# A Mamba block and a mixture of experts on eight cores: KEEP from 6 to 0, no products of zeros ahead of the first expert layer

## The chip, the cores and the metric

One Trainium2 chip, eight cores. Each core takes one of the eight batches of x (512 tokens of 128 features) with all the weights; the cores don't exchange anything. The time is the device time of one execution in microseconds (us), of the slowest core.

## What is computed

```python
x = x + _layernorm(attn(_layernorm(x), ...))      # attn: the Mamba block below, plus its input
x = x + _layernorm(ffn(_layernorm(x), ...))       # ffn: 8 experts, the best 2 of each token

# the Mamba block, on xn = layernorm(x) * g + b
xi, z = split(xn @ W_in)                          # 256 inner channels each
xc = silu(causal_conv4(xi) + conv_b)
dt_lo, Bm, Cm = split(xc @ W_xp)                  # 8, 16 and 16 columns
delta = softplus(dt_lo @ W_dt + dt_bias)
h = h * exp(delta_t * A) + (delta_t * u_t) * B_t  # 256 channels x 16 states, 512 steps
y_t = sum_n(h * C_t)
out = ((y + xc * D_skip) * silu(z)) @ W_out + x

# the experts, for e in range(8)
h = relu(x @ W1[e] + b1[e]); y = h @ W2[e] + b2[e]
final += y * router_weight[:, e]                  # zero but for the token's best two
```

All arithmetic is on 32-bit floats.

## The kernel before, in words

A core works on its 512 tokens in four chunks of 128 (c = 0 to 3). The instructions of each engine stand in an order written out by hand: the tables TENSOR, SCALAR, VECTOR and GPSIMD (lines 30 to 110) give each step of an engine its place, and a loop at the end of each engine's function issues what is due at place 0, 1, 2 and so on. Semaphores tie the engines together.

Ahead of the tables' loops come the layer norm of x, the input projection with the convolution, and the x projection that gives dt, B and C. Then, chunk by chunk, for pairs of states i = 8c + p (p = 0 to 7):

- PE, `fill_drive(i)` (L849): spreads B of two states over a bank of PSUM (three banks, `vb`), once DVE has scanned pair i - 3.
- DVE, `drive(i)` (L1117): multiplies the bank by delta * u; `add_carry(i)` (L1131) adds what the chunk before left; `scan(i)` (L1143) runs the recurrence along the tokens.
- ACT, `decay(j)` (L624): exp(delta * A) of one state, two instructions.
- POOL, `multiply_c(i)` (L509) and for some pairs `add_pair(i)` (L516): the scanned states times C.
- PE, `sum_states(i)` (L872): adds the products up in `ypsum`, by transposing matmuls; `skip(c)` (L859) begins this sum with xc * D_skip.

When a chunk's eight pairs are summed, it goes through the output turn: DVE `gate(c)` (L1151), PE `turn_y(c)` (L886), ACT `turn_y(c)` (L644), PE `project_out(c)` (L894, L896), then the two layer norms on DVE and ACT up to `experts_input(c)` on DVE (L1166), which writes `xf`. PE turns `xf` (`turn_f`, L901) and multiplies it with the router (`router`, L905); DVE, POOL and ACT make the routing weights. The experts of the chunk follow: PE `layer1` (L937) into two banks `hpsum`, ACT `relu` (L672), PE `layer2` (L954), DVE `add_expert` (L1198). These steps of chunk c are woven with the scans of chunk c + 1. Those of the last chunk have PE nearly to themselves.

Between the output projection of chunk 0 (place 30 of TENSOR) and the turn of its `xf` (place 42) stand the places `'keep': [32, 33, 34, 36, 37, 38, 39, 40, 41, 47, 48, 49]`, with the fills of pairs at 31, 35 and 46 around them. The loop (L997 to L1002) takes the k-th of these places for k below KEEP, and issues there a product of `ident` with 256 columns of `idle`, a tile that DVE set to zero at the start (L1027). The product goes to `hpsum[0]`, and nothing reads it:

```python
def keep_busy():
    pe.matmul(hpsum[0][:, 0:DI], ident[:, :], idle[:, 0:DI], start=True, stop=True)
```

A matmul of 32-bit floats with separate weights is two MATMUL instructions in the trace (so 6 calls are x12), a transposing one is one.

Of the kernel before, what the change touches and what calls it, by code (L numbers as in the profile page):

```python
# [20 lines left out]
RS_COL = 384  # L21
DRIVEN = [[0, 0, 0, 0, 0, 0, 0, 0], [0, 0, 0, 0, 0, 0, 0, 0]]
JOINT = 4
KEEP = 6
PAIRED = [[0, 0, 0, 0, 0, 0, 0, 0],
# [87 lines left out]
def due(places, at):  # L113
    return [k for k, place in enumerate(places) if place == at]
# [6 lines left out]
def mamba_moe_kernel(nc, x, ln_g, ln_b, W_in, conv_w, conv_b, W_xp, W_dt, dt_bias, A_log, D_skip,  # L121
# [23 lines left out]
    with ctx:  # L145
# [580 lines left out]
        def _(pe):  # L726
# [6 lines left out]
            def keep_busy():  # L733
                pe.matmul(hpsum[0][:, 0:DI], ident[:, :], idle[:, 0:DI], start=True, stop=True)  # L734
# [247 lines left out]
            for at in steps(TENSOR):  # L982
# [14 lines left out]
                for k in due(TENSOR["keep"], at):  # L997
                    if k == 0 and KEEP > 0:
                        pe.wait_ge(gz_ready, 2)
                        pe.wait_ge(idle_zeroed, 1)  # L1000
                    if k < KEEP:
                        keep_busy()  # L1002
# [292 lines left out]
```

## Time and profile before

| | us |
|---|---|
| time, median of 3 runs (lowest to highest) | 126.08 (125.53 to 126.13) |
| time of the profiled execution | 126.35 |
| its span, slowest core (6) | 124.5 |
| spans of the eight cores | 122.9 to 124.5 |
| mean granted clock of TensorE, by core | 0.956 to 0.981 |
| PE busy | 110.0 |
| ACT busy | 97.7 |
| DVE busy | 95.0 |
| POOL busy | 77.7 |

The span goes from the first to the last instruction of a core; the time holds 1.85 us more, around it. Engines: PE is the matrix engine (TensorE), PEld its weight loads, DVE the vector, ACT the scalar and POOL the GpSimd engine, SP issues most DMAs. The granted clock is the share of TensorE's full clock that the chip's throttle passes: 1.00 is 2.4 GHz, 0.50 is 1.2 GHz. L734 is line 734 of the kernel.

### The profile page before, as it was taken

The numbers are of one execution on the slowest core, as the hardware profiler recorded it, in microseconds if no ns is written. First come the engines' busy times: TensorE is split into PE (matmuls) and PEld (weight loads), VectorE is DVE, ScalarE is ACT, GpSimd is POOL, SyncE is SP. The second block draws the span as 40 slices with busy tenths as digits, with TensorE's granted clock in tenths as the row PEclk, the third lists the DMA queues.
The fourth block names the chain that finished last, engine by engine and source line by source line (L and its number), as shares of the span: only waits on it lengthen the run. The fifth ranks groups of instructions, "written<-read, shape, count | busy, mean of one in ns | idle before, by whom it ended". The sixth has DMA issues, their size and how long they took to land.

```text
span 124.5 us, 2614 instructions; the slowest of 8 cores (122.9 to 124.5 us)
## 1 busy us (share of the span) xinstructions
PE 110.0 (88%) x792; PEld 99.7 (80%) x792; DVE 95.0 (76%) x245; ACT 97.7 (78%) x335; POOL 77.7 (62%) x129
## 2 busy tenths in 40 slices
PE   5387999799488998989999999999998999999960
PEld 5175846665366897989999999999997999999960
DVE  3557689998967999999999998999998554313451
ACT  2576899995986999999999789979995348749721
POOL 5014939969598589999999899586976001630000
PEclk9999999999655799999999999999999999999999
DMA  3540198700499999803600000000000000000200
GB/s 84 133 149 0 14 173 271 268 1 8 88 268 232 315 228 309 252 7 95 242 0 11 0 0 0 0 5 0 0 0 5 0 0 5 0 5 0 63 0 21
DMA packets 6685, 10.12 MB, mean 81 GB/s; under 512 B 1560, under 2 KB 3216, under 8 KB 6672
## 3 DMA queue, kind: packets, MB, share of 16 engines
q1 hardware_dynamic: 6252, 9.83, 28.6%
q10 hardware_dynamic: 420, 0.14, 0.4%
q8 instruction: 6, 0.10, 0.3%
q14 instruction: 7, 0.06, 0.1%
HBM read 9.67 MB, written 0.29 MB: 80 GB/s over the span
## 4 chain that ended last, share of the span: by engine, by line
PE 69%; DVE 12%; ACT 5%; POOL 4%; issue 3%; DMA 3%; ACTq 1%; DVEq 0%; POOLq 0%
PE opsum L954 19%; PE hpsum L937 17%; PE ypsum L872 8%; DVE hst L1143 5%; PE hpsum L734 3%; PE ypsum L954 3%; PE vb L937 3%; DMA rows<-in_L_attn_ln_b 3%; POOL pring L509 3%; PE vb L849 3%; PE work L789 2%; ACT decays L624 2%; PE work L896 2%; DVE vb L1117 1%; PE work L894 1%
## 5 line engine op out<-in xcount | busy, mean ns | idle before, releaser
L509 POOL TENSOR_TENSOR pring<-hst,cb 128x512 f32<-128x512 f32 x32 | 40.7, 1276 | 6.7 <-DVE hst L1143 6.1
L624 ACT ACTIVATE decays<-delta,Amat 128x127 f32<-128x127 f32 x128 | 39.9, 394 | 0.0
L1143 DVE TENSOR_TENSOR_SCAN hst<-decays,vb 128x512 f32<-128x512 f32 x32 | 38.2, 1210 | 0.9 <-ACT decays L624 0.8
L672 ACT ACTIVATE hb<-hpsum,late_cols 128x128 f32<-128x128 f32 x112 | 32.3, 368 | 4.0 <-PE hpsum L937 3.7
L954 PE MATMUL opsum<-w,hb 128*128 128x128 f32 x224 | 31.4, 277 | 0.5 <-DVE acc L1198 0.5
L937 PE MATMUL hpsum<-xft,w 128*128 128x128 f32 x224 | 30.3, 276 | 0.0
L954 PEld LDWEIGHTS opsum<-w,hb 128*128 128x128 f32 x224 | 28.0, 192 | 1.0 <-DVE acc L1198 0.9
L937 PEld LDWEIGHTS hpsum<-xft,w 128*128 128x128 f32 x224 | 27.7, 192 | 0.0
L1117 DVE TENSOR_TENSOR vb<-du,vb 128x512 f32<-128x512 f32 x32 | 21.1, 681 | 0.2 <-PE vb L849 0.2
L872 PE MATMUL ypsum<-ident,pring 128*128 128x128 f32 x104 | 17.0, 292 | 1.1 <-POOL pring L509 0.6
L872 PEld LDWEIGHTS ypsum<-ident,pring 128*128 128x128 f32 x104 | 13.3, 151 | 2.3 <-POOL pring L509 0.9
L1198 DVE SCALAR_TENSOR_TENSOR acc<-opsum,wr,acc 128x128 f32<-128x128 f32 x28 | 9.7, 348 | 7.0 <-PE opsum L954 4.1
L849 PE MATMUL vb<-xd,pick 128*128 128x256 f32 x32 | 12.5, 412 | 2.7 <-DVE hst L1143 2.2
L849 PEld LDWEIGHTS vb<-xd,pick 128*128 128x128 f32 x32 | 6.5, 214 | 5.0 <-DVE hst L1143 3.4
L516 POOL TENSOR_TENSOR pring<-pring 128x256 f32<-128x256 f32 x12 | 8.8, 730 | 0.7
L470 POOL TENSOR_SCALAR ex<-lg,mx 128x8 f32<-128x8 f32 x4 | 1.3, 316 | 11.2 <-DVE mx L1175 11.2
L762 PE MATMUL hpsum<-xnT,wconv 128*128 128x384 f32 x16 | 7.1, 575 | 0.0
L422 POOL TENSOR_TENSOR wconv<-win,conv_raw 128x128 f32<-128x128 f32 x8 | 4.0, 536 | 3.2 <-DVE xn L1051 3.2
L731 PE MATMUL vb<-ident 128*128 128x64 f32 x18 | 4.6, 430 | 1.5 <-POOL ident L397 1.5
L440 POOL TENSOR_SCALAR dskip<-xc,late_cols 128x128 f32<-128x128 f32 x8 | 4.8, 611 | 1.2 <-ACT xc L579 1.2
L731 PEld LDWEIGHTS vb<-ident 128*128 128x128 f32 x18 | 4.1, 325 | 1.8 <-POOL ident L397 1.5
L672 ACT ACTIVATE hb<-vb,late_cols 128x128 f32<-128x128 f32 x16 | 4.7, 380 | 0.1
(139 smaller groups left out, 151.0 us busy)
## 6 DMA issues: line engine op xcount, KB each, us to landing
cb<-c_dram SPq DMA_DIRECT2D x6, 512.0 KB, 6.5
w<-in_L_ffn_W SPq DMA_DIRECT2D x2, 1024.0 KB, 9.8
cb<-c_dram SPq DMA_DIRECT2D x4, 256.0 KB, 6.3
conv_raw<-in_L_attn_conv_w SPq DMA_DIRECT2D x1, 512.0 KB, 4.3
out_x<-xo SPq DMA_DIRECT2D x4, 64.0 KB, 1.6
xs<-in_L_attn_x SPq DMA_DIRECT2D x1, 192.0 KB, 4.0
win<-in_L_attn_W_in ACTq DMA_DIRECT2D x1, 128.0 KB, 2.9
wz<-in_L_attn_W_in SPq DMA_DIRECT2D x1, 128.0 KB, 4.3
```

The lines of the kernel that those rows point to most:

```text
L509: pool.tensor_tensor(pring[:, i % RP, :, :, :], hst[:, 2 * p:2 * p + 2, :, :], cb[:, c % CBUF, 2 * p:2 * p + 2, :].unsqueeze(2).broadcast_ ...
L516: pool.tensor_tensor(pring[:, i % RP, 0, :, :], pring[:, i % RP, 0, :, :], pring[:, i % RP, 1, :, :], ALU.add).then_inc(p_ready, 1)
L624: act.activation(decays[:, slot(c), n, h, 1:P], delta[:, h, c * P + 1:(c + 1) * P], ACT.Exp, scale=Amat[:, h, n:n + 1]).then_inc(exp_done, 1)
L672: last = act.activation(hb[:, i % HID, f, :], hidden_bank(c, e)[:, f * P:(f + 1) * P], ACT.Relu, bias=late_cols[:, B1C + u:B1C + u + 1])
L731: pe.matmul(bank[:, 0:P // 2], ident[:, :], ident[:, 0:P // 2], start=True, stop=True)
L849: pe.matmul(vb_flat[i % VB][:, DI:2 * DI], pick[:, p:p + 1].broadcast_to([XR, P]), xd[:, :, span(c)], start=True, stop=True).then_inc(b_fi ...
L872: last = pe.matmul(ypsum[:, h * P:(h + 1) * P], pring[:, i % RP, s, h, :], ident[:, :], is_transpose=True, start=False, stop=(p == NP - 1 ...
L937: last = pe.matmul(hidden_bank(c, e)[:, f * P:(f + 1) * P], w1[:, e, f * P:(f + 1) * P], xft[:, c, :], start=(f == 0), stop=(f == FC - 1), ...
L954: last = pe.matmul(bank[:, 0:D], hb[:, i % HID, f, :], w2[:, e, f, :], start=(f == 0), stop=(f == FC - 1), skip_group_check=True)
L1117: dve.tensor_tensor(v, du[:, :, span(c)].unsqueeze(1).broadcast_to([P, 2, NH, P]), spread.unsqueeze(2).broadcast_to([P, 2, NH, P]), ALU.mu ...
L1143: dve.tensor_tensor_scan(hst[:, 2 * p:2 * p + 2, :, :].rearrange("p s h t -> p (s h t)"), decays[:, slot(c), 2 * p:2 * p + 2, :, :].rearra ...
L1198: dve.scalar_tensor_tensor(out=acc[:, c, :], in0=expert_bank(c, e)[:, 0:D], scalar=wr[:, c, e:e + 1], in1=acc[:, c, :], op0=ALU.mult, op1= ...
```

## The change

One constant that the order's loop reads is set from 6 to 0. The branch at L998 is then false, so the two waits of PE ahead of the first product (for the second gate's silu, and for the zeroed tile) are not issued either. The memset of `idle` on DVE stays.

```diff
 JOINT = 4
-KEEP = 6
+KEEP = 0
 PAIRED = [[0, 0, 0, 0, 0, 0, 0, 0],
...
                 for k in due(TENSOR["keep"], at):
                     if k == 0 and KEEP > 0:
                         pe.wait_ge(gz_ready, 2)
                         pe.wait_ge(idle_zeroed, 1)
                     if k < KEEP:
                         keep_busy()
```

PE's order from the output projection of chunk 0 (L894, L896) to the turn of its `xf` (L901), as the difference of the two kernels (one row is one call or several alike; `vb` is the drive bank, `hpsum` the bank of the products of zeros):

```order
 L894 MATMUL work<-xh,ident 128x128
 L896 MATMUL work<-wout,yg 128x128 x2
-L849 MATMUL vb<-xd,pick 128x256
-L734 MATMUL hpsum<-idle,ident 128x256 x3
-L849 MATMUL vb<-xd,pick 128x256
-L734 MATMUL hpsum<-idle,ident 128x256 x3
+L849 MATMUL vb<-xd,pick 128x256 x2
 L901 MATMUL work<-ident,xf 128x128
 L859 MATMUL ypsum<-ident,dskip 128x128 x2
```

The two groups of three products are gone, the two fills stand side by side, and nothing else moves; DVE, ACT, POOL and SP have the same rows as before.

PE's order from there on, in the changed kernel (the router L905, the first expert layer L937 on the turned input `xft`, the fills L849 that DVE's drives need, the sums L872), where the order before has the same rows:

```order
L859 MATMUL ypsum<-ident,dskip 128x128 x2
L872 MATMUL ypsum<-ident,pring 128x128 x2
L905 MATMUL work<-wrt,xft 128x8
L849 MATMUL vb<-xd,pick 128x256
L937 MATMUL hpsum<-xft,w 128x128 x4
L849 MATMUL vb<-xd,pick 128x256
L872 MATMUL ypsum<-ident,pring 128x128 x4
L937 MATMUL hpsum<-xft,w 128x128 x8
L872 MATMUL ypsum<-ident,pring 128x128 x6
L849 MATMUL vb<-xd,pick 128x256 x2
```

None of these rows moved against another. The second L849 row here is the fill for the second of two drives that DVE runs one behind the other.

## Rows read from the trace of the kernel before

**Rows 1.** The page: its head, and the busy time of PE.
```profile
span 124.5 us, 2614 instructions; the slowest of 8 cores (122.9 to 124.5 us)
PE 110.0 (88%) x792; PEld 99.7 (80%) x792; DVE 95.0 (76%) x245; ACT 97.7 (78%) x335; POOL 77.7 (62%) x129
```

**Rows 2.** Stretches of core 6: length, busy us of PE, PEld, DVE, ACT, POOL, PEclk, DMA.
```profile
44.00:49.00 5.00, 5.00 (x44) 4.70 (x41) 4.89 (x13) 4.72 (x19) 4.44 (x11) 1.00 1.01 261
...
57.00:75.00 18.00, 18.00 (x162) 17.92 (x160) 17.48 (x44) 16.73 (x65) 16.99 (x26) 1.00 0.17 60
...
91.00:96.50 5.50, 5.01 (x46) 4.77 (x45) 4.66 (x10) 4.05 (x15) 3.62 (x3) 1.00 0.01 3
96.50:120.50 24.00, 23.84 (x213) 23.61 (x211) 9.63 (x41) 14.66 (x59) 3.70 (x12) 1.00 0.03 10
```

**Rows 3.** Timeline of PE, core 6: start, us, engine, line, what, idle before and releaser.
```profile
33.71 2.76 PE L872 MATMUL ypsum<-ident,pring 128*128 128x128 f32 x12
37.08 0.66 PE L886 MATMUL work<-ident,ygt 128*128 128x128 f32 x2 [0.61 <-DVE ygt L1151]
38.30 0.76 PE L894 MATMUL work<-xh,ident 128*128 128x128 f32 x2 [0.56 <-ACT yg L644]
...
39.93 2.55 PE L734 MATMUL hpsum<-idle,ident 128*128 128x256 f32 x6
...
42.44 1.46 PE L734 MATMUL hpsum<-idle,ident 128*128 128x256 f32 x6
43.74 0.27 PE L901 MATMUL work<-ident,xf 128*128 128x128 f32 x1
...
44.85 1.05 PE L937 MATMUL hpsum<-xft,w 128*128 128x128 f32 x8
45.66 0.37 PE L849 MATMUL vb<-xd,pick 128*128 128x256 f32 x1
...
49.61 0.38 PE L849 MATMUL vb<-xd,pick 128*128 128x256 f32 x1 [0.51 <-DVE hst L1143]
...
53.30 0.44 PE L872 MATMUL ypsum<-ident,pring 128*128 128x128 f32 x2 [0.41 <-POOL pring L516]
```

**Rows 4.** Stretches of half a us of core 6, where the clock changes.
```profile
31.50:32.00 0.50, 0.41 (x2) 0.20 (x2) 0.50 (x1) 0.50 (x2) 0.00 (x0) 0.90 0.00 0
...
42.00:42.50 0.50, 0.50 (x4) 0.41 (x3) 0.50 (x1) 0.47 (x4) 0.00 (x0) 0.86 1.15 356
```

**Rows 5.** The line of the products of zeros, core 6: durations in ns, first and last start.
```profile
L734 PE MATMUL hpsum<-idle,ident x12: 379/402/634, 39.9 to 43.5; 128*128 128x256 f32 x12
```

**Rows 6.** The line of the gate's silu, core 6, its second instruction.
```profile
L584 ACT ACTIVATE gz<-hpsum x1: 597/597/597, 29.4 to 29.4; 128x512 f32<-128x512 f32 x1
```

**Rows 7.** Timeline of DVE, core 6.
```profile
43.05 0.34 DVE L1166 SCALAR_TENSOR_TENSOR xf<-x,mvc,work 128x128 f32<-128x128 f32 x1
...
45.70 1.28 DVE L1117 TENSOR_TENSOR vb<-du,vb 128x512 f32<-128x512 f32 x2
...
47.22 2.33 DVE L1143 TENSOR_TENSOR_SCAN hst<-decays,vb 128x512 f32<-128x512 f32 x2
```

**Rows 8.** A stretch of core 4, with its head.
```profile
core 4 of [0, 1, 2, 3, 4, 5, 6, 7], span 122.9 us
...
31.90:37.00 5.10, 3.45 (x15) 2.84 (x15) 4.00 (x8) 4.54 (x14) 4.70 (x8) 0.67 0.96 310
```

**Rows 9.** Timeline of PE, core 4.
```profile
32.77 0.48 PE L849 MATMUL vb<-xd,pick 128*128 128x256 f32 x1 [1.42 <-DVE hst L1143]
...
36.42 0.41 PE L886 MATMUL work<-ident,ygt 128*128 128x128 f32 x2 [0.61 <-DVE ygt L1151]
```

**Rows 10.** Timeline of PE, core 6, in the first 20 us.
```profile
10.49 1.20 PE L789 MATMUL work<-xc,wxp 128*128 128x128 f32 x4 [0.89 <-ACT xc L572]
...
14.85 2.76 PE L762 MATMUL hpsum<-xnT,wconv 128*128 128x384 f32 x4
...
18.40 1.45 PE L762 MATMUL hpsum<-xnT,wconv 128*128 128x384 f32 x4
```

## The prediction

> **What bounds the kernel now.** I read the head of the page first, then the stretches of core 6 (the slowest, 124.5 us of span), then the granted clock, then the order on PE around the removed products, then what waits for PE behind them.
>
> The page shows PE busy for 110.0 of 124.5 us [rows 1]. The stretches say where that matters [rows 2]: PE is busy 5.00 of 5.00 us from 44 to 49, 18.00 of 18.00 from 57 to 75 and 23.84 of 24.00 from 96.5 to 120.5. DVE is nearly full in the first of these (4.89 of 5.00) and far from full in the last (9.63 of 24.00). So from 44 us on PE has no room in which to catch up. What makes it late by 49 us is still there at 120, except for what three waits take in: 0.51 us before 49.61 (for a scan of DVE), 0.41 before 53.30 (for the pair sum of POOL) [rows 3], and the hole of about 0.49 that is all that PE's 5.01 of 5.50 us between 91 and 96.5 leave [rows 2].
>
> The granted clock is the other thing to see. It falls from 1.00 (2.4 GHz) to 0.50 (1.2 GHz) at 31.9 us: the half microsecond from 31.5 has a mean of 0.90. It comes back at 42.14, since the half microsecond from 42.0 has a mean of 0.86 [rows 4]. At the fall PE was nearly empty (0.20 us busy in that half microsecond). Ahead of the rise it was busy without a gap from 38.30, so for 3.8 us, and some 2.2 us of this were products of zeros [rows 3, 5].
>
> **The change, part by part.** It takes away 6 calls, which are 12 matmul instructions of 128x256 in two groups of six: 2.55 us at half clock (39.93) and 1.46 us nearly all at full clock (42.44) [rows 3, 5]. It also takes away two semaphore waits ahead of the first. What they wait for (the gate's silu and a memset of DVE's first instructions) was done long before: the silu starts at 29.4 and takes 0.6 us [rows 6]. They cost nothing. No DMA and nothing on DVE, ACT, POOL or SP changes.
>
> *The time of the products themselves.* They fill a hole: PE has nothing but one fill of the drive bank to do until DVE hands over xf. That operation starts at 43.05 and takes 0.34 us [rows 7], so xf is there at 43.39, and PE takes it up at 43.74 [rows 3] because the last zero products stand ahead of it. Removing them brings the router's input forward by 43.74 - 43.39 = 0.35 us. The fill inside the hole would take about 0.2 us more streaming at half clock, under DVE's scan of 1.22 us: nothing.
>
> *The clock.* Without the products PE is busy from 38.30 to about 40.1 and then idle, but for a fill, until 43.4. I expect no rise at 42.14. Core 6 itself shows that such a burst is not enough: from 33.71 PE ran twelve transposes in 2.76 us, right behind a fill, and the clock stayed at 0.50 for another 5.7 us [rows 3, 4]. So the dense work, which starts at 43.4, starts at 1.2 GHz, and the rise comes only after some time of unbroken work. How long it takes is bounded from three places:
> - Core 4: PE starts at 32.77 [rows 9]; the clock over 31.9 to 37.0 has a mean of 0.67 [rows 8], so 3.4 us of these 5.1 were at 0.50. The output turn that takes 0.66 us on core 6 takes 0.41 there at 36.42 [rows 3, 9], so the rise was before that. This is about 3.4 us of work ahead of the rise, the shortest case.
> - The removed products themselves: 3.8 us [rows 3].
> - The start of the kernel: PE is busy from 10.49 without a gap of note, and four 384-column products take 2.76 us at 14.85 but 1.45 us at 18.40 [rows 10]. The rise was near 18.1, after about 7.6 us. (The clock column shows 1.00 there; the durations tell it was half.)
>
> The time that is low is 3.4 to 7.6 us. The new stretch is nearer to the 3.8 us row by its kind of work (full 128-row products), but it begins with the wait of the router for its turned input, as the one at the start of the kernel begins with short pieces, and the slowest of eight cores counts, whichever has the longest. I take 5.2 us: low until 48.6. Work at half clock loses half of its time, so PE loses 2.6 us. The rate is the trace's: the output turn at 0.66 against 0.41 us, the four wide products at 2.76 against 1.45.
>
> *What is late next.* DVE's pair of drives at 45.70 [rows 7] needs the fill that PE issues at 45.66. Between 43.74 and 46.03 PE has about 2 us of streaming, which at half clock takes about 4; from 43.4 the fill ends near 47.5. DVE has done its first drive by 46.35 and waits about 1.2 us. It has no room either (4.89 of 5.00), so the two scans at 47.22, and the POOL products that wait for them, are late by about that much. The wait of PE for DVE's scan ahead of 49.61 is taken in whole (PE is late by over 2 us, the scan by 1.2): 0.51 us back. The wait of 0.41 us for POOL ahead of 53.30 I count as nothing, since POOL has become late too. Its bounds are 0 and 0.41. The hole before 96 ends on a chain of ACT and DVE that is as late as PE: nothing, with bounds 0 and 0.49.
>
> *The sum.* + 2.6 (clock) - 0.35 (xf earlier) - 0.51 (wait taken in) = + 1.74 us. The profiled execution took 126.35 us, so 128.1 by its own time. It stands 0.27 us over the median of the runs shown (126.08), so I predict **127.8 us**.
>
> *The ends.* Shortest low time and every wait taken in: 1.7 - 0.35 - 0.51 - 0.41 - 0.49 = - 0.06, so 126.0. Longest and none taken in: 3.8 - 0.35 = + 3.45, so 129.5.
>
> One rule speaks against this size. The Trainium skill, page "TensorE: Matmul & The Clock Gate", section on the clock gate, puts the penalty of a clock ramp at below 1% of a typical kernel's span. By it this change would cost less than 1.26 us, and the kernel would stay below 127.4. The trace so far doesn't contradict it.
>
> Rows that bear on this: core 4 is low for 3.4 us and ends at 122.9, core 6 for 10.2 us and ends at 124.5 [rows 1, 4, 8]. So 6.8 us more at half clock came with 1.6 us more of span, a quarter rather than a half. But that low time lies in 32 to 42 us, where PE waits for others; the new low time lies where PE has none to wait for.
>
> **The rivals.**
> 1. *The low clock is hidden, not slower.* The place is the joint of PE and DVE at 45.66 to 49.61. DVE is 4.89 of 5.00 us busy there, so DVE may be what sets the pace, and PE's lateness goes into the waits. With the clock back after t us of dense work the loss is t/2, and 0.35 + 0.51 us are there to pay for it. It decides for t below 1.7 us; with the two doubtful waits (0.41, 0.49) for t below 3.5, so core 4's 3.4 us would do. For it: core 4's early rise, and a fill or two in the hole that may help. Against: PE is full from 57 to 75, and 3.4 us is the shortest of the cases. Time: 126.0 (- 0.06), and up to 126.6 with one doubtful wait not taken in.
> 2. *The clock stays low far longer*, until 54 us or so, because PE has small holes once it waits for a late DVE. The twelve products at 33.71 that did not raise the clock on core 6 speak for it; against it stand 5.00 of 5.00 us busy from 44 to 49 at full clock, and only more at half. The loss is (54 - 43.4)/2 = 5.3, less 0.86: + 4.4 us, 130.5.
> 3. *The removed products were only in the way.* If the fill and the projection raise the clock at 42 anyway, only the 0.35 us are left: 125.7. Against: PE has 1.8 us of work between 38.30 and 40.1, and the 2.76 us from 33.71 did not do on core 6 before.
>
> **How the numbers follow.** A measurement of this kernel can tell about 0.5% (0.63 us) from no change, so "same" is 125.45 to 126.7. My case has 0.80, all of it slower by more. Rival 1 has 0.13 (same), rival 2 0.04 (slower), and 0.03 go to rival 3: its own 0.35 us would lie within the bound, but I give its chance to faster, for gains behind it that no row shows. So faster 0.03, same 0.13, slower 0.84. The range goes from 126.6, where rival 1 ends, to 129.0, half a microsecond short of the longest case. It leaves out about 2 in 10.
>
> **What would show it.** The rows of the zero products are gone and PE is empty from about 40.1 to 43.4, but for one fill. The granted clock is 0.50 past 42.14, to near 48.6 on core 6, and its eight-instruction groups of the first expert layer take near 1.9 us rather than 1.05 [rows 3]. The input turn starts at 43.4. DVE waits about 1.2 us for PE before its second drive of the pair at 45.70. PE has no wait before 49.61. The cores whose clock was back at 36 (core 4) lose it again in the hole and are about as much longer. From 57 to 75 PE is as full as before, only later. The prediction is wrong if the clock is at 1.00 by 45 us, if PE is late by 50 us and no longer late at 60, or if DVE doesn't wait at all.

## The result

Without the products the kernel takes 127.94 us (median of 4 runs, 127.58 to 128.31), against 125.88 before (125.53 to 126.13). The ratio is 1.0156, with a 95% interval from 1.0131 to 1.0182. That is 2.06 us more between the medians; 127.8 was forecast. The profiled execution took 127.58 us, the shortest of the four, and its slowest core is core 4 with 125.7 us of span.

The spans and clocks of the eight cores, from the view by core:

```profile
core 0: 125.0 us, clock 0.945
core 1: 125.3 us, clock 0.946
core 2: 124.1 us, clock 0.959
core 3: 125.3 us, clock 0.946
core 4: 125.7 us, clock 0.932
core 5: 125.4 us, clock 0.946
core 6: 125.6 us, clock 0.932
core 7: 124.1 us, clock 0.959
```

No core is left at the 0.969 to 0.981 that five of them had before. The lower the clock, the longer the span: 0.959 goes with 124.1, 0.945 and 0.946 with 125.0 to 125.4, 0.932 with 125.6 and 125.7.

The ratios, this one and those of the experiments, leave disturbed executions out, and with them every execution more than 1.5% above the fastest of the same kernel, which drops four and three undisturbed ones in experiment 6 and leaves three of 14 in experiment 8.

Stretches of core 4 in the changed kernel (length, busy us of PE, PEld, DVE, ACT, POOL, PEclk, DMA), the answer to [rows 2, 4]:

```profile
38.00:40.00 2.00, 1.91 (x8) 1.62 (x8) 1.17 (x5) 1.46 (x6) 1.92 (x3) 0.50 1.00 328
40.00:43.00 3.00, 0.00 (x0) 0.00 (x0) 2.92 (x11) 2.86 (x12) 1.33 (x2) 0.50 0.85 266
43.00:48.00 5.00, 5.00 (x24) 4.96 (x25) 3.94 (x13) 3.80 (x14) 4.49 (x9) 0.50 1.00 309
...
48.00:49.00 1.00, 1.00 (x10) 1.00 (x10) 1.00 (x1) 0.06 (x1) 0.05 (x1) 0.91 0.86 221
...
57.00:75.00 18.00, 18.00 (x160) 17.70 (x159) 17.44 (x46) 16.63 (x64) 16.97 (x26) 1.00 0.18 60
```

PE is empty for 3 us ahead of 43, then busy for 5.00 of 5.00 us at half clock. The mean of 0.91 from 48 to 49 puts the rise at 48.18. It was at 42.14 on core 6 before. From the turn of xf to the rise, PE runs 5.2 us at half clock on core 4, 5.6 on core 1 and 4.0 on core 2; the other cores lie between these. Behind the rise, PE is as full as it was (18.00 of 18.00 from 57 to 75). Note DVE and ACT from 43 to 48: 3.94 and 3.80 of 5.00. Before, they had 4.89 and 4.72 of the 5 us from 44.

Timeline of PE, core 4 of the changed kernel, the answer to [rows 3]:

```profile
43.00 0.47 PE L901 MATMUL work<-ident,xf 128*128 128x128 f32 x1 [3.09 <-DVE xf L1166]
43.27 0.63 PE L859 MATMUL ypsum<-ident,dskip 128*128 128x128 f32 x2
...
44.41 0.56 PE L849 MATMUL vb<-xd,pick 128*128 128x256 f32 x1
44.77 1.91 PE L937 MATMUL hpsum<-xft,w 128*128 128x128 f32 x8
46.33 0.56 PE L849 MATMUL vb<-xd,pick 128*128 128x256 f32 x1
...
49.63 0.82 PE L872 MATMUL ypsum<-ident,pring 128*128 128x128 f32 x6
50.21 0.48 PE L849 MATMUL vb<-xd,pick 128*128 128x256 f32 x2
50.53 1.05 PE L937 MATMUL hpsum<-xft,w 128*128 128x128 f32 x8
51.82 0.27 PE L909 MATMUL work<-ident,wr 128*8 128x128 f32 x1 [0.24 <-POOL wr L489]
...
54.55 0.44 PE L872 MATMUL ypsum<-ident,pring 128*128 128x128 f32 x2 [0.48 <-POOL pring L516]
```

The first eight instructions of layer 1 take 1.91 us (1.05 before), the next ones of this kind behind the rise 1.05 again. The two fills at 50.21 stand side by side: the wait of 0.51 us for DVE's scan between them is gone.

Timelines of DVE and POOL, same core:

```profile
42.61 0.34 DVE L1166 SCALAR_TENSOR_TENSOR xf<-x,mvc,work 128x128 f32<-128x128 f32 x1
...
46.93 0.70 DVE L1117 TENSOR_TENSOR vb<-du,vb 128x512 f32<-128x512 f32 x1 [0.95 <-PE vb L849]
```

```profile
49.81 0.20 POOL L485 TENSOR_TENSOR ex<-ex,tied 128x8 f32<-128x8 f32 x1 [1.75 <-ACT ex L652]
49.97 1.28 POOL L509 TENSOR_TENSOR pring<-hst,cb 128x512 f32<-128x512 f32 x1
```

DVE's second drive of the pair waits 0.95 us for PE. POOL waits 1.75 us for ACT's exponentials of the router, and this the prediction did not have.

**The sum again, from the two profiles.** The layer norm's `xf` starts at 43.05 on core 6 before and at 42.61 on core 4 now, so each time is counted from there.

| from the start of xf, us | before | changed | late by |
|---|---|---|---|
| xf's turn on PE (L901) | 0.69 | 0.39 | - 0.30 |
| the six sums (L872; 48.16 before, 49.63 now) | 5.11 | 7.02 | 1.91 |
| layer 1 behind the fills (49.83, 50.53) | 6.78 | 7.92 | 1.14 |
| turn of the routing weights (L909; 50.72, 51.82) | 7.67 | 9.21 | 1.54 |
| sum behind POOL's pair (53.30, 54.55) | 10.25 | 11.94 | 1.69 |
| end of the span (124.5, 125.7) | 81.4 | 83.1 | 1.7 |

So the low clock costs 1.91 + 0.30 = 2.2 us, the fills' wait gives 0.77 back, two waits for POOL take 0.55 again, and of the 1.69 us that PE is late at 54.55, all is there at the end.

This sum is of one core of one execution of each kernel. The two executions differ by 1.23 us (126.35 and 127.58), the medians by 2.06: the first lies 0.47 above its kernel's median and the second 0.36 below. And core 4 now is 0.44 us ahead of core 6 before already at the output turn (L886 at 36.64 and at 37.08), which the change doesn't touch; counting from xf takes that out (1.23 + 0.44 = 1.67).

### The profile page after: what moved, and what is told of

The parts are those of the page before. It is cut to its first block, busy times and chain, and to the rows that moved or that the text cites. A ratio compares the mean times of both kernels' runs of the same rounds, so it can differ in the third digit from the quotient of the medians.

```text
span 125.7 us, 2589 instructions; the slowest of 8 cores (124.1 to 125.7 us)
## 1 busy us (share of the span) xinstructions
PE 109.0 (87%) x780; PEld 99.1 (79%) x780; DVE 95.3 (76%) x245; ACT 97.4 (77%) x335; POOL 77.5 (62%) x129
## 4 chain that ended last, share of the span: by engine, by line
PE 66%; DVE 14%; ACT 6%; issue 5%; POOL 4%; DMA 2%; DVEq 0%; POOLq 0%; ACTq 0%
PE opsum L954 19%; PE hpsum L937 17%; PE ypsum L872 8%; DVE hst L1143 5%; PE ypsum L954 3%; PE vb L937 3%; PE vb L849 2%; DMA xs<-in_L_attn_x 2%; POOL pring L509 2%; PE work L789 2%; DVE vb L1117 2%; ACT decays L624 2%; PE work L896 2%; PE work L894 1%; POOL pring L516 1%
## 5 line engine op out<-in xcount | busy, mean ns | idle before, releaser
L937 PE MATMUL hpsum<-xft,w 128*128 128x128 f32 x224 | 31.4, 283 | 0.0
L937 PEld LDWEIGHTS hpsum<-xft,w 128*128 128x128 f32 x224 | 28.9, 199 | 0.0
L872 PE MATMUL ypsum<-ident,pring 128*128 128x128 f32 x104 | 17.8, 300 | 1.2 <-POOL pring L509 0.7
L872 PEld LDWEIGHTS ypsum<-ident,pring 128*128 128x128 f32 x104 | 13.8, 156 | 2.5 <-POOL pring L509 1.1
L849 PE MATMUL vb<-xd,pick 128*128 128x256 f32 x32 | 12.5, 426 | 2.0 <-DVE hst L1143 1.5
L849 PEld LDWEIGHTS vb<-xd,pick 128*128 128x128 f32 x32 | 6.7, 228 | 4.1 <-DVE hst L1143 2.5
```

The source lines that it names most:

```text
L849: pe.matmul(vb_flat[i % VB][:, DI:2 * DI], pick[:, p:p + 1].broadcast_to([XR, P]), xd[:, :, span(c)], start=True, stop=True).then_inc(b_fi ...
L872: last = pe.matmul(ypsum[:, h * P:(h + 1) * P], pring[:, i % RP, s, h, :], ident[:, :], is_transpose=True, start=False, stop=(p == NP - 1 ...
L937: last = pe.matmul(hidden_bank(c, e)[:, f * P:(f + 1) * P], w1[:, e, f * P:(f + 1) * P], xft[:, c, :], start=(f == 0), stop=(f == FC - 1), ...
```

## The experiments

All ratios are to the kernel before, run in turn on the same chip, with a 95% interval. Experiments 1, 3, 4 and the first of 6 share one chip, 2, 7, 8 and the first of 5 another, the rest of 5 and 6 a third.

**1. The products are there, but narrow.** They keep their places and their waits.

```diff
-pe.matmul(hpsum[0][:, 0:DI], ident[:, :], idle[:, 0:DI], start=True, stop=True)
+pe.matmul(hpsum[0][:, 0:32], ident[:, :], idle[:, 0:32], start=True, stop=True)
```

> The six products of zeros stay in their places with both waits, but stream 32 columns instead of 256. Theory 1 (they count because they keep PE at work until the clock rises): the clock of most cores stays at 0.50 past 42 us until about 48, and the time is that of the changed kernel, 1.6% over before (1.013 to 1.019). Theory 2 (their presence in the queue, or the two waits, holds something back or in order that DVE or ACT profit from): the time is that of before, ratio 0.997 to 1.003.

Measured: 1.016 (1.0132 to 1.0189), 128.11 us. The line of the products and one stretch, core 1 of this run:

```profile
L734 PE MATMUL hpsum<-idle,ident x12: 255/401/401, 40.1 to 42.5; 128*128 128x32 f32 x12
```

```profile
42.00:48.50 6.50, 5.81 (x28) 5.64 (x28) 5.43 (x17) 5.37 (x20) 5.32 (x10) 0.50 1.03 272
```

PE on the same core, as a timeline and as a stretch:

```profile
40.09 1.32 PE L734 MATMUL hpsum<-idle,ident 128*128 128x32 f32 x6
```

```profile
39.00:43.60 4.60, 3.91 (x21) 3.78 (x19) 3.69 (x14) 3.92 (x16) 3.50 (x4) 0.50 1.01 313
```

The rival (theory 2) falls: the twelve instructions stand in their places with both waits, the clock stays at 0.50 to 48.5, and the time is that of the changed kernel. So neither their place in the queue nor their waits are worth anything; rival 3 of the prediction falls with this too. What it is in a wide product that brings the clock back, this run does not tell apart. A narrow one streams an eighth of the columns, and it also keeps PE busy for less time: a group of six takes 1.32 us and not 2.55 [rows 3], and from 39.00 to 43.60 PE is busy for 3.91 of 4.60 us, where core 6 before has 4.60. (The median of 402 ns in [rows 5] mixes the two clocks: a wide product takes up to 634 ns at half clock and 379 at full; a narrow one takes 401 at half.)

**2. Real data instead of zeros.**

```diff
-idle[:, 0:DI]
+xnT[:, PAD:PAD + DI]
```

> As before, but the six products take 256 columns of the turned input of the block instead of zeros. Theory 1: what is multiplied does not matter, only that PE streams; clock and time as before, ratio 0.997 to 1.003. Rival (real data draws more current and the clock is held lower, or zeros are what keeps it high): the clock of some cores stands at another level, and the ratio is 1.005 or more.

Measured: 0.9991 (0.9962 to 1.0019). The granted clock of its slowest core has a mean of 0.53 from 31 to 42 us and is 1.00 from 42 on, as before. What is multiplied plays no part that can be seen.

**3. Half of the products.** `KEEP = 3` leaves the first group.

> KEEP = 3: only the group of three ahead of the second fill stays. Theory 1: cores whose clock was low up to there get it back at 40 to 42 us as before and keep it, since only about a microsecond is left until xf; they lose nothing or win the 0.35 us for which the second group held xf up. Cores whose clock was back at 36 may lose it once more near 43, and then end as the changed kernel does. Ratio between 1.000 and 1.010, with cores of both kinds in the profile. Rival (all six are needed): 1.013 or more on all cores.

Measured: 1.0061 (1.0031 to 1.0091). Stretches of core 4 (span 125.0), then of core 1 (124.6):

```profile
37.00:43.00 6.00, 3.22 (x19) 2.61 (x20) 5.88 (x16) 5.35 (x21) 5.24 (x7) 1.00 0.95 258
43.00:47.00 4.00, 3.80 (x21) 3.56 (x20) 3.11 (x10) 3.14 (x13) 3.68 (x7) 0.61 1.04 236
```

```profile
37.00:43.00 6.00, 4.87 (x16) 3.82 (x16) 5.09 (x13) 4.45 (x17) 4.49 (x6) 0.58 0.93 267
43.00:47.00 4.00, 3.27 (x27) 3.03 (x28) 3.89 (x13) 4.00 (x16) 3.42 (x6) 1.00 1.04 231
```

Both kinds of core are in one execution. Core 4 came with the clock high and lost it in the emptier hole, just as the dense work began. Core 1 came with it low, won it back by 43 and kept it. Cores 4 and 7 are of the first kind and end last, at 125.0 and 124.9. The six cores of the second kind end between 123.0 and 124.6. Since the slowest core counts, the kernel is slower for the two.

**4. PE late without the clock.** The kernel before, with four more products of zeros inside the first expert's layer 1, 1.7 us at full clock.

```diff
+    'late': [51, 51, 51, 51],
...
-                for k in due(TENSOR["turn_later"], at):
-                    if driven(1):
-                        turn_later()
+                for k in due(TENSOR["late"], at):
+                    pe.matmul(opsum[:, 0:DI], ident[:, :], idle[:, 0:DI],
+                              start=True, stop=True)
```

The step `turn_later`, whose lines in the loop they take, is issued in neither kernel, as `driven(1)` is false.

> KEEP = 6 as before, and four products of zeros more (eight instructions of 256 columns, 1.7 us at full clock) in the middle of the first expert's layer 1, behind the first xf, so with the clock high. They make PE late by 1.7 us at the same place as the low clock does, with no change of clock. Theory (PE sets the pace from there on, what it is late by stays but for some 0.5 to 0.8 us that its waits take in): + 0.9 to 1.2 us, ratio 1.007 to 1.010, and DVE waits about 1 us or more for its second drive of the pair. Rival (DVE sets the pace, PE's lateness goes into waits): ratio under 1.003.

Measured: 1.0123 (1.0083 to 1.0163), so 1.5 us, a little more than was expected. Timelines of PE and DVE, core 6:

```profile
45.55 1.89 PE L995 MATMUL opsum<-idle,ident 128*128 128x256 f32 x8
...
51.37 0.38 PE L849 MATMUL vb<-xd,pick 128*128 128x256 f32 x1 [0.32 <-DVE hst L1143]
```

```profile
48.05 0.70 DVE L1117 TENSOR_TENSOR vb<-du,vb 128x512 f32<-128x512 f32 x1 [1.58 <-PE vb L849]
```

PE is made late at the place where the low clock makes it late, and the rest follows alike: DVE waits 1.58 us, the wait for the scan shrinks (0.32 from 0.51), and the time goes up by nearly what PE lost. This decides against rival 1: DVE was busy for 4.89 of 5.00 us there before, yet waits hide only some 0.2 of the 1.7 us, because DVE waits for the same PE. PE's lateness alone, with the clock high, is enough for such a loss.

**5. What made POOL late.** The changed kernel, with the router's exponentials (place 46 of ACT) ahead of the relus at 43 to 45.

```diff
-KEEP = 6
+KEEP = 0
...
-    'route_exps': [46, 86, 118, 149],
+    'route_exps': [43, 86, 118, 149],
...
-    'relu': [43, 44, 45, 47,
+    'relu': [44, 45, 46, 47,
```

> The changed kernel (KEEP = 0), with ACT's exponentials of the router ahead of the first six relu halves' first three instead of behind them, so that they no longer wait behind work that waits for a slow PE. If the late POOL comes from there (POOL waits 1.75 us for these exponentials in the changed kernel), POOL's next products come up to 0.9 us earlier, PE's waits for POOL near 51.8 and 54.5 us shrink, and the time is 0.3 to 0.7 us under the changed kernel's: ratio 1.010 to 1.014 over before. If POOL is late because of DVE's scans, as the prediction put it, the time stays: 1.015 to 1.017.

Measured: 1.0079 (1.0058 to 1.0101). As the chip was another one than the changed kernel's, both ran again, together, with the same move on the kernel before:

> The changed kernel once more, beside the next run on the same chip: ratio 1.013 to 1.019 again.

> The changed kernel with the router's exponentials ahead of the relus, once more, now on the chip of the changed kernel itself. If ACT's order made POOL late, 0.5 to 1.0 us under the changed kernel: ratio 1.006 to 1.011. If the first measurement only fell on a chip with a smaller effect, the two have the same ratio.

> The kernel before with the router's exponentials ahead of the relus. With the clock high from 42 us the relus end 1.5 us earlier and hold POOL up by little (PE waits 0.41 us for POOL near 53): ratio 0.996 to 1.001. If the order of ACT is worth as much here as with KEEP = 0, about 0.7 us, it is no part of the loss by the clock: ratio 0.994 or less.

Measured: changed kernel 1.0154 (1.013 to 1.0178), with the move 1.0132 (1.0106 to 1.0157), kernel before with the move 0.9997 (0.9971 to 1.0023). The first run gains more than was expected (1.010 to 1.014), the second less (1.006 to 1.011). Timelines of POOL and PE, core 7 of the first run of the changed kernel with the move (its xf starts at 42.41):

```profile
47.93 0.20 POOL L485 TENSOR_TENSOR ex<-ex,tied 128x8 f32<-128x8 f32 x1
48.96 1.27 POOL L509 TENSOR_TENSOR pring<-hst,cb 128x512 f32<-128x512 f32 x1 [0.83 <-DVE hst L1143]
```

```profile
49.86 0.82 PE L872 MATMUL ypsum<-ident,pring 128*128 128x128 f32 x6
...
54.90 0.71 PE L954 MATMUL opsum<-w,hb 128*128 128x128 f32 x4 [0.71 <-DVE acc L1198]
```

```profile
48.00:49.00 1.00, 1.00 (x7) 1.00 (x7) 1.00 (x2) 0.00 (x0) 0.17 (x2) 0.57 0.95 277
```

The wait of POOL for ACT is gone and its product comes 0.8 us earlier (6.55 us behind xf's start, not 7.36). So that wait was from ACT's order, where exponentials stood behind relus that waited for a slow PE. The product still comes later than in the kernel before, where it started 5.67 us behind xf (48.72 on core 6): 0.88 of its 1.69 us stay with the move, and POOL now waits for DVE's scan (0.83 us). So about half of POOL's lateness came through DVE and half through ACT. The time follows only in part. PE has no wait for POOL any more, and one of 0.71 us for DVE's sum instead, whose start ACT gives (L662) behind the same late relus. This core also has its clock back only at 48.86 (0.57 from 48 to 49), 6.1 us behind the turn of xf and not 5.2, and its six sums come 7.45 us behind xf and not 7.02. How much the move is worth with KEEP = 0 stays open: the medians on the common chip are 0.34 us apart (128.28 and 127.94) with intervals that overlap, while the two measurements of this one kernel, on two chips, differ by more than their intervals.

**6. The clock kept up from 30 us on.** Six more products in holes that PE has ahead of the output projection.

```diff
+    'early': [22, 24, 24, 24, 29, 30],
...
+                for k in due(TENSOR["early"], at):
+                    if k == 0: pe.wait_ge(gz_ready, 2); pe.wait_ge(idle_zeroed, 1)
+                    keep_busy()
                 for i in due(TENSOR["fill_drive"], at):
...
-                    if k == 0 and KEEP > 0:
-                        pe.wait_ge(gz_ready, 2)
-                        pe.wait_ge(idle_zeroed, 1)
```

> KEEP = 6 as before, and six products of zeros more in the holes of PE at 30 to 38 us: one behind the time steps, three while PE waits for the scan ahead of the third fill, one each ahead of the two output turns. Theory 1: the clock does not fall at 31 to 33 us, the sums of the states, the output turn and the projection run at 2.4 GHz, xf comes 1 to 2 us earlier, and the end with it by 0.8 to 1.6 us: ratio 0.987 to 0.994, mean clock 0.99 or more on all cores. Rival (the chain up to xf is set by DVE and ACT, or the products stand in its way): ratio 0.997 or more in spite of the clock.

Measured: 0.9941 (0.9907 to 0.9976). With both sets and the move of experiment 5 together:

> Both sets of products (those in the holes at 30 to 38 us and the six ahead of xf) and the router's exponentials ahead of the relus: the version that may beat both kernels. Ratio 0.988 to 0.995; cores on which the second chunk's C lands late (POOL waits 1 us or more for it) end near 124, the others near 122.

Measured: 0.9949 (0.992 to 0.9978), 125.04 to 126.32 us. The first version also took 126.40 to 127.97 us four times and the second 126.93 to 127.53 three times, with a mean clock of 0.986 or more on every core. Counted with these, the medians are 125.92 us (126.12 before) and 125.99 (126.27 before), each 0.2% less. So a gain of half a per cent is not shown; what is shown is that the clock stays up and xf comes earlier. The move adds nothing to be seen. Timeline of PE, core 3 of the latter (span 122.0):

```profile
31.07 1.46 PE L734 MATMUL hpsum<-idle,ident 128*128 128x256 f32 x6
32.64 0.39 PE L849 MATMUL vb<-xd,pick 128*128 128x256 f32 x1
32.87 1.79 PE L872 MATMUL ypsum<-ident,pring 128*128 128x128 f32 x12
...
41.01 0.33 PE L901 MATMUL work<-ident,xf 128*128 128x128 f32 x1 [0.69 <-DVE xf L1166]
```

The twelve sums take 1.79 us, not 2.76 [rows 3], and the turn of xf comes at 41.01 instead of 43.74. All eight cores have a mean clock of 0.997 or more. Six of them end at 122.0 to 122.6, two at 124.0. The waits of those two (core 2, then core 4) say why:

```profile
POOL pring L509 <- DMA cb<-c_dram: 2.1, 1, 2.1
```

```profile
POOL pring L509 <- DMA cb<-c_dram: 2.3, 1, 2.3
```

In the first version's profile it is the same: cores 3 and 5 wait for C by 2.4 and 2.5 us and end last, at 124.3 and 124.6. Once the clock no longer holds, the slowest core is one where the second chunk's C arrives late.

**7. The early products alone**, without the six ahead of xf.

> The six products of zeros in the holes at 30 to 38 us, and none in the hole ahead of xf (KEEP = 0). The clock is high up to 38 us, falls in the empty hole ahead of xf on every core, and comes back near 46 or 47 us. Theory 1: xf comes 1 to 2 us earlier than before and the loss behind it is the one of the change, about 1.7 us, so the two nearly cancel: ratio 0.998 to 1.008, and 1.0 to 1.3% above the run with both sets of products. Rival (once the clock is high up to 38 us the hole ahead of xf is too short to lose it): ratio as with both sets, 0.994 or less.

Measured: 1.003 (1.0015 to 1.0046). Stretches of core 3 (span 125.0):

```profile
31.00:38.00 7.00, 6.12 (x36) 4.38 (x36) 6.86 (x11) 6.96 (x21) 5.20 (x8) 1.00 0.77 162
41.00:48.00 7.00, 6.29 (x30) 6.26 (x31) 6.09 (x17) 4.51 (x17) 5.68 (x10) 0.52 1.01 277
```

The clock is high up to 38 and low again in the dense part. So the hole ahead of xf needs its products in any case. What the early ones gain is nearly what is lost behind.

**8. C first.** Experiment 6 with both sets, and SP waits for the landing of the second chunk's C ahead of the later half of W1.

```diff
-            load_c(1)
+            load_c(1); sp.wait_ge(c_loaded[1], 2 * 16)
             load_w1(1)
```

> The run with both sets of products, and SP waits for the landing of the second chunk's C before it issues the later half of W1. In that run POOL waited 2.5 us for this C on core 5 (124.6 us of span), and not on core 4 (121.9). Theory: with the clock high this transfer sets the pace of the slow cores; alone it lands before 37 us on every core, all cores end near 122 us, ratio 0.980 to 0.988. Rival: the weights that now come later are late for the fifth expert or for layer 2, PE waits there: ratio 0.99 or more.

Measured: 0.9991 (0.9958 to 1.0024). There is no gain, and the rival's wait is there. The ratio rests on three executions of 125.87 to 126.72 us. Six others took 129.1 to 130.7 us, and in each of them one core at least, with a clock of 0.966 to 0.973, ends past 127. Waits of core 4 in the profiled execution, one of the six (130.24 us; core 4 has 128.4 us of span), and a stretch of it:

```profile
PE opsum L954 <- DMA w<-in_L_ffn_W: 4.2, 1, 4.2
POOL pring L509 <- DMA cb<-c_dram: 1.0, 1, 1.0
```

```profile
44.00:60.00 16.00, 11.10 (x73) 10.01 (x72) 10.16 (x21) 9.16 (x35) 11.68 (x20) 0.79 0.81 223
```

It is the only core that still waits for C, but cores 4, 6 and 7 wait for expert weights, by 4.2, 1.2 and 0.9 us. On core 4 that wait is a new hole of PE, and the clock goes low once more behind it (0.79 from 44 to 60). So of the nine executions below 137 us the edit made six slower than any such of the kernel before (126.8 us at most on this chip). Whether another order of the transfers gives both in time was not tried.

## Why the prediction was right, and where it was not

- **The clock.** Right in kind on every core. In length too on the slowest core of this execution: low from 43.0 to 48.18, 5.2 us, as taken. That the figure was met is in part luck: the working left 3.4 to 7.6 us open, and the cores of this one execution have 4.0 to 5.6. The price was too high: 2.2 us instead of 2.6. About half of the difference lies between the turn of xf and the fill ahead of layer 1. The turn starts at 43.74 before and at 43.00 now, the fill at 44.41 now, and before at:

```profile
44.65 0.36 PE L849 MATMUL vb<-xd,pick 128*128 128x256 f32 x1
```

So these steps take 1.41 us, not 0.91: 0.50 are lost, where half of the 1.41 would be 0.70. I put this down to the short waits between PE and ACT around the router's input, which don't grow with the clock; the rest is spread over layer 1 and its fills.
- **The fall at 31.9.** The prediction calls PE nearly empty there, with 0.20 us. That is the column of the weight loads; PE itself was busy for 0.41 of 0.50 us [rows 4]. No term of the sum uses it.
- **xf earlier.** 0.30 us of 0.35.
- **DVE's drive waits.** 0.95 us where about 1.2 was said.
- **The wait ahead of 49.61 taken in.** Yes, and with what stood around it 0.77 us rather than 0.51.
- **The wait for POOL counted as nothing.** This is the step that missed. Not only was nothing taken in, the two waits for POOL cost 0.55 us more. And POOL was late only in part because of DVE's scans, as the prediction put it: by experiment 5, ACT's order makes up 0.81 of its 1.69 us, as POOL waited 1.75 us for exponentials that stood behind relus. The prediction followed PE's lateness to DVE and on to POOL, and left out ACT, whose relus wait for layer 1 directly.
- **The number.** It is partly luck that the sum came out at 1.7 against 1.74: the clock term was 0.4 too large and 0.26 more was taken in, which about made up for the 0.55 that was missed. And 127.8 lies as near to 127.94 as it does because it was counted from 126.08, the median known then; over all executions the kernel before has 125.88, and the measured rise is 2.06 us.
- **Cores with an early rise lose the clock again.** Yes, cores 2 and 7. But they are not as much longer as the others: both end at 124.1, where the three such cores of the kernel before ended at 122.9 to 123.6. Stretches of core 2 of the changed kernel:

```profile
36.00:39.00 3.00, 1.81 (x10) 1.25 (x10) 2.96 (x7) 2.38 (x9) 2.92 (x6) 1.00 0.95 323
39.00:43.00 4.00, 1.06 (x6) 1.02 (x6) 3.92 (x11) 3.94 (x17) 3.18 (x3) 0.52 1.05 276
43.00:46.00 3.00, 3.00 (x16) 3.00 (x15) 1.94 (x8) 1.94 (x8) 2.69 (x5) 0.51 0.93 265
```

- **The one per cent.** The Trainium skill, page "TensorE: Matmul & The Clock Gate", section on the clock gate, has the penalty of a ramp below 1% of a typical kernel's span. Here a low clock that ends at 48.2 us and not at 42.1 costs 1.56%, with an interval from 1.31, so for this kernel the measurement goes against it. The low clock now lies where the whole rest of the kernel waits for PE.
- **Rivals.** The hidden low clock fell by the result itself and by experiment 4, the products in the way by experiment 1. A clock low to 54 us (rival 2) occurred on no core of the profiled execution.

## What to carry to other kernels

Work that computes nothing can be worth its place if it keeps PE streaming through a hole right ahead of dense work; look at the granted clock at the first dense microseconds, on every core, before such work is taken out. Price a low clock by where it lies: in the kernel before, 6.8 us more of it ahead of PE's waits went with 1.6 us more of span, a quarter (two cores compared, no run of its own); in the changed kernel, 5.2 us of it in dense work went with 1.7 us, a third. Then follow the lateness to every engine that waits for PE, in each engine's own order: a short instruction behind a long wait is what holds up the third engine.

## What the runs showed that was not expected

- Narrow products in the same places are no substitute: one of 32 columns takes 401 ns in the profile at half clock, with a weight load of about 333 ns beside it, and one of 256 takes up to 634 [rows 5]. With the narrow ones the clock stays low.
- The mean clock column shows 1.00 on core 6 at 14.85 us, while durations tell of half clock until about 18 us [rows 10].
- The same kernel with the same change stood at 1.0079 and at 1.0132 on two chips, each with an interval of 0.0026 or less to either side, where the changed kernel itself repeated at 1.0156 and 1.0154. Differences of half a per cent are better read within one chip, and the low stretch of single cores differs too (5.2 and 6.1 us behind the turn of xf on the two cores shown).
- With the clock at 1.00 from 20 us on (experiment 6), cores end at 121.9 to 122.0 us of span at best, against 122.9 to 124.5 before. The largest difference left between cores, some 2 us, then goes with the landing of one transfer.
